# Running a batch's output stage in pieces between later batches' attention tiles

## The diff under test

Stage 3 of batches 0 to 5 is cut into pieces that run between attention tiles: batch b's pieces start at tile 110 + 64 b and are spread over 63 tiles. They share one PSUM bank (psX). In those pieces x * sigmoid(1.702 x) is made of three instructions, half of x (ACT), a tanh (ACT) and a multiply (DVE), where one ACT instruction stood before; the last two batches keep that one. Batch 6 has its first pieces between the last tiles; its rest and batch 7 follow the tiles. A tile's neighbours are now four heads of one query block, so that one bias buffer holds four heads of a query block; v is multiplied once per eight tiles, with 256 query rows where there were 512. Turned tiles have three PSUM banks where they had four, and two buffers of eight tiles in SBUF. POOL adds the mask for all but one of a batch's 16 blocks (more are left to PE in the first 28). The weights of stage 3 are loaded and split earlier, one piece in 14 tiles where it was 32.

```diff
 KR = HD * NP3
-
 UNITS = B * H
 N = UNITS * NT
-NB, NP, NS, EARLY, MORE = 5, 8, 3, 5, 21
+NQ, GT, ST = N // 4, 16, 64
+NB, NS = 5, 3
 NH = 4
-LAG, XLAG, PSTEP, CLAG, SLAG, FIRST = 4, 1, 4, 2, 12, 20
-
-ON_PE = (3, 8, 13)
-
-ALONE, BY_PE = 25, 6
+LAG, FIRST = 4, 20
+
+BY_PE = 6
+
+ALONE = 25
 FIRST_TILES = 3
-EARLY_C = 486
-
-QK_STEP, ROWS_AT = 6, (184, 248, 312, 376, 440)
+QK_AT, ROWS_AT = (3, 7), (30, 38, 46, 54, 62)
+LOAD_W, STEP_W, SPLIT_W = 24, 14, 11
+
+
+C0 = 110
+PRJ_AT, TURN_AT = (0, 1, 3, 4), (11, 14)
+UP_AT = ((17, 18), (20, 21), (24, 25), (27, 28), (30, 32), (34, 35), (37, 38), (40, 41))
+DOWN_AT = ((44, 45, 46, 48), (49, 50, 51, 52), (54, 56, 57, 58), (59, 60, 61, 62))
+OS_AT = (53, 63)
+LOOPED = B - 2
 NR = 32
 MIX = [1, 1, 1, 1, 1, 2, 2, 1, 1, 1, 1, 1, 1, 1, 0]
-SIDE_A, SIDE_END, SIDE_C = (1, 3), (0, 1, 1, 1, 2, 2, 2, 2), (1, 2, 3)
+SIDE_A, SIDE_END = (1, 3), (0, 1, 1, 1, 2, 2, 2, 2)
 PI = 3.1415925
-
-
 class Port:
...
 def on_pool(u):
-    return u >= BY_PE and u % 16 not in ON_PE
-
-
-
-DIVIDE = [u for u in range(UNITS) if on_pool(u)][-2]
+    return u >= BY_PE and (u % 16 not in (3, 7, 11, 15) if u < 28 else u % 16 != 8)
...
+def pv_at(n):
+
+    if n in (FIRST, FIRST + 1):
+        return n - FIRST
+    return (n - 13) // 8 if n > FIRST + 1 and n % 8 == 5 else None
+
+
+def batch_at(n, o):
+
+    b, r = divmod(n - C0 - o, ST)
+    return b if r == 0 and 0 <= b < B - 1 and (b < LOOPED or o <= 16) else None
...
             def scores(n):
-                u, t = divmod(n, NT)
-                b, h = divmod(u, H)
-                g = u // 8
-                s = psS[n % NS][:, :]
+                Q, j = divmod(n, 4)
+                b, s = n // ST, n // GT
+                t = Q % NT
+                ps = psS[n % NS][:, :]
                 P.wait_ge(v_max, n - NS + 1)
-                if not on_pool(u):
+                if not on_pool(Q):
                     P.wait_ge(a_mb, NT * (b + 1))
                     P.wait_ge(v_idb, 1)
-                    e.matmul(s, idb[:, :], mb[b % 2][:, t, :], start=True, stop=False)
-                P.wait_ge(d_q[g % 2][h % 8 // 2], 32 * (g // 2 + 1))
-                e.matmul(s, qs[g % 2][:, h % 8, t * 128:(t + 1) * 128], ks[g % 2][:, h % 8, :], start=on_pool(u), stop=True).then_inc(p_sc, 1)
+                    e.matmul(ps, idb[:, :], mb[b % 2][:, t, :], start=True, stop=False)
+                P.wait_ge(d_q[s % 2][j // 2], 32 * (s // 2 + 1))
+                e.matmul(ps, qs[s % 2][:, j, t * 128:(t + 1) * 128], ks[s % 2][:, j, :], start=on_pool(Q), stop=True).then_inc(p_sc, 1)
...
-            def context(gi, kk):
-                b = gi // 4
-                a, v = evacs(16 * gi + 15)
+            def context(w):
+                gi, i = divmod(w, 2)
+                b, hg = divmod(gi, 4)
+                a, v = evacs(8 * w + 7)
                 P.wait_ge(a_ev, a)
                 P.wait_ge(v_ev, v)
                 P.wait_ge(d_vb[b % 2], 16 * (b // 2 + 1))
                 P.wait_ge(a_cv, gi)
                 P.wait_ge(v_vz, 1)
-                for g in range(4):
-                    u = 4 * gi + g
-                    ins = e.matmul(psV[32 * g:32 * g + VW, :], vs[b % 2][:, kk, u % H, :], pt[u % NP][:, kk, :], start=kk == 0, stop=kk == NT - 1)
-                if kk == NT - 1:
-                    ins.then_inc(p_pv, 1)
+                for kk in range(NT):
+                    for g in range(4):
+                        ins = e.matmul(half_bank(psV[32 * g:32 * g + VW, :], i), vs[b % 2][:, kk, 4 * hg + g, :], pt[w % 2][:, g, kk, :], start=kk == 0, stop=kk == NT - 1)
+                ins.then_inc(p_pv, 1)
+
...
+            def up(b, m, kks, bank):
+                ms = slice(m * 128, (m + 1) * 128)
+                P.wait_ge(g_cw, 5)
+                P.wait_ge(v_lTl, NK * (b + 1))
+                if b < LOOPED:
+                    P.wait_ge(a_x1, NM * b + m)
+                for kk in kks:
+                    for j, (a, c) in enumerate(((0, 0), (0, 1), (1, 0))):
+                        ins = e.matmul(bank[:, :], wl["1"][a][:, kk, ms], lT[c][:, kk, :], start=kk == 0 and j == 0, stop=kk == NK - 1 and j == 2)
+                if kks[-1] == NK - 1:
+                    ins.then_inc(p_up, 1)
+
...
+            def third_stage(n):
+                b, o = divmod(n - C0, ST)
+                if n < C0 or b == LOOPED and o > 16:
+                    return
+                if o in PRJ_AT:
+                    project(b, PRJ_AT.index(o), psX)
+                if o in TURN_AT:
+                    kk = TURN_AT.index(o)
+                    P.wait_ge(v_res, NT * (b + 1))
+                    turn_l(b, kk, psX, hl)
+                for m in range(NM):
+                    if o in UP_AT[m]:
+                        kk = UP_AT[m].index(o)
+                        up(b, m, (kk,), psX)
+                for t in range(NT):
+                    if o in DOWN_AT[t]:
+                        i = DOWN_AT[t].index(o)
+                        down2(b, t, (2 * i, 2 * i + 1), psX)
             def attention(n):
+                nonlocal scored
                 if n == 0:
                     P.wait_ge(v_qr, 4 * (B - 2))
                 if n == 19:
                     P.wait_ge(v_v, NT * B)
-                if n < N:
-                    scores(n)
-                if 0 <= n - LAG < N:
+                w = pv_at(n)
+                if scored <= n:
+                    scores(scored)
+                    scored += 1
+                if n >= LAG:
                     turn_p(n - LAG)
-                for kk in range(NT):
-                    m = n - LAG - CLAG - PSTEP * kk
-                    if 0 <= m < N and m % 16 == 15:
-                        context(m // 16, kk)
-
-
...
+            for m in range(4, NM):
+                P.wait_ge(a_gel2, m - 3)
+                up(b, m, both, ups[m % 4])
+                if m == 5:
+                    context(8 * B - 1)
+            sum_banks = [psT[0].rearrange("p t q -> p (t q)"), psT[1].rearrange("p t q -> p (t q)")]
+            prj_banks = [psT[2].rearrange("p t q -> p (t q)"), psS[0]]
+            every = tuple(range(NM))
             P.wait_ge(a_ev, evacs(N - 1)[0])
             P.wait_ge(v_ev, evacs(N - 1)[1])
+            for t in range(NT - 1):
+                down2(b, t, every, sum_banks[t // 2])
+            P.wait_ge(a_gel2, NM)
             for t in range(NT):
-                project(0, t)
-            while at <= N + LAG + CLAG + 3 * PSTEP - 1:
-                attention(at)
-                at += 1
+                project(B - 1, t, prj_banks[t // 2])
+            down2(b, NT - 1, every, sum_banks[1])
+            b = B - 1
+            for kk in range(NK):
+                turn_l(b, kk, (psX, psS[1])[kk], hl7)
+            P.wait_ge(v_res, NT * B)
+            ups = [psS[2], prj_banks[0], prj_banks[1]]
+            for m in range(NM):
+                P.wait_ge(a_gel2, NM + m - 2)
+                up(b, m, both, ups[m % 3])
             for t in range(NT):
-                project(1, t)
-            turn_l(0)
-            for b in range(B):
-                for m in range(NM):
-                    up(b, m)
-                if b + 2 < B:
-                    for t in range(NT):
-                        project(b + 2, t)
-                for t in range(NT - 1):
-                    down2(b, t)
-                if b + 1 < B:
-                    turn_l(b + 1)
-                down2(b, NT - 1)
-
-
+                P.wait_ge(v_os, 2 * b - 1 + t // 2)
+                down2(b, t, every, (sum_banks[0], sum_banks[0], sum_banks[1], psS[1])[t])
...
+            def halved(b, m):
+
+                k = NM * b + m
+                P.wait_ge(p_up, k + 1)
+                P.wait_ge(g_b1, 1)
+                P.wait_ge(v_fTl, k - 1)
+                e.activation(chf[m % 2][:, :], psX[:, :], ACT.Identity, bias=b1h[:, m:m + 1], scale=0.5).then_inc(a_x1, 1)
+
+            def tanh(b, m):
+                k = NM * b + m
+                P.wait_ge(a_x1, k + 1)
+                P.wait_ge(p_lT, NK * (b + 1))
+                P.wait_ge(v_f, k - 1)
+                e.activation(th[m % 2], chf[m % 2][:, :], ACT.Tanh, scale=1.702).then_inc(a_th, 1)
+
+            def high_f(b, m):
+                if b == 0:
+                    P.wait_ge(d_p[1][0], PT * B // 2)
+                    P.wait_ge(d_p[1][1], PT * B // 2)
+                P.wait_ge(v_f, NM * b + m + 1)
+                P.wait_ge(p_dn, NT * b)
+                copy(fT[0][:, m, :], chf[m % 2][:, :], a_fTh)
+
...
+            def scaled(b, m):
+                P.wait_ge(a_th, NM * b + m + 1)
+                e.scalar_tensor_tensor(out=chf[m % 2][:, :], in0=th[m % 2], scalar=1.0, in1=chf[m % 2][:, :], op0=ALU.add, op1=ALU.mult).then_inc(v_f, 1)
+
+            def low_f(b, m, f):
+                P.wait_ge(a_fTh, NM * b + m + 1)
+                low(fT[1][:, m, :], f, fT[0][:, m, :], v_fTl)
+
...
+                for kk in range(NK):
+                    if o == TURN_AT[kk] + 2:
```

(272 more changed lines are left out.)

427 lines of the change are left out of this document (153 added, 274 removed).

## The program it belongs to

```python
# stage 1, with the weights of the batch's expert
h  = gelu(x @ Wi[e] + bi[e])                      # 256 -> 1024
y  = layernorm(h @ Wo[e] + bo[e] + x) * gamma[e] + beta[e]
x  = layernorm(y) * (1 + scale) + shift           # scale, shift from the timestep
q, k, v = x @ Wq + bq, x @ Wk + bk, x @ Wv + bv   # 16 heads of 16 columns
# stage 2: attention, 16 heads, 512 x 512 scores, with a bias read from HBM (128 MB in all) and a mask
scores = (q / 4) @ k.T + bias;  scores[mask] = -inf
ctx = softmax(scores) @ v
# stage 3
x  = x + ctx @ Wo + bo
h  = layernorm(x) * g2 + beta2
f  = h @ W1 + b1                                  # 256 -> 1024
out = x + (f * sigmoid(1.702 * f)) @ W2 + b2
```

## Baseline

| | before |
|---|---|
| median of 3 runs | 1005.61 us (1004.97 to 1007.13) |
| the profiled execution | 1005.74 us, span 1004.0 us |
| PE busy | 974.0 us, 97% of the span |
| DVE busy | 840.3 us, 84% |
| ACT busy | 748.7 us, 75% |
| POOL busy | 690.3 us, 69% |
| DMA | 275.26 MB, mean 274 GB/s |
| granted PE clock | full speed in every slice |

### Its profile

How to read it: one execution, slowest core, us unless ns; L and a number is a source line. 1 busy time by engine, 2 the same in 40 slices (tenths; PEclk the granted TensorE clock), 3 DMA queues, 4 the chain that set the end, 5 groups by cost and what they waited for, 6 DMA issues and landing times.

```text
span 1004.0 us, 19634 instructions
## 1 busy us (share of the span) xinstructions
PE 974.0 (97%) x6680; PEld 735.0 (73%) x6746; DVE 840.3 (84%) x1984; ACT 748.7 (75%) x1234; POOL 690.3 (69%) x365
## 2 busy tenths in 40 slices
PE   8999999999899999999999999999999899999998
PEld 6879988999665566565665656666565699999898
DVE  6699999997969999999999999999999665555653
ACT  7754575546689999999999999999999544444444
POOL 2666766765167988989999899898988734444210
PEclk9999999999999999999999999999999999999999
DMA  8748879879999999999999999999998422221001
GB/s 276 275 132 284 261 256 315 299 250 325 374 302 403 405 388 387 402 403 369 387 364 365 366 361 392 377 353 365 346 354 263 138 86 78 71 69 42 22 23 42
DMA packets 141412, 275.26 MB, mean 274 GB/s; under 512 B 19954, under 2 KB 76018, under 8 KB 141186
## 3 DMA queue, kind: packets, MB, share of 16 engines
q1 hardware_dynamic: 140882, 273.93, 77.1%
q10 hardware_dynamic: 432, 0.07, 0.0%
HBM read 222.03 MB, written 51.92 MB: 273 GB/s over the span
## 4 chain that ended last, share of the span: by engine, by line
PE 62%; ACT 29%; DVE 5%; issue 2%; DMA 1%; POOL 0%; SPq 0%; DVEq 0%; ACTq 0%; POOLq 0%
PE psH L619 17%; ACT t_bt L957 16%; PE psO L619 16%; PE psT L735 11%; ACT t_pt L847 8%; PE psS L724 5%; PE psV L748 5%; PE psQ L619 4%; PE psA L619 2%; PE psS L722 1%; ACT t_mb L979 1%; ACT t_cv L847 1%; DVE t_y L1105 1%; ACT t_chf L1022 1%; ACT t_cTh L847 1%
## 5 line engine op out<-in xcount | busy, mean ns | idle before, releaser
L1508 POOL TENSOR_TENSOR t_bt<-t_bt,t_mb 128x1024 f32<-128x1024 f32 x198 | 418.6, 2151 | 44.6 <-DMA t_bt<-in_fside_Bx16xSxS 44.6
L1289 DVE CUSTOM_DVE_ANT_0 t_bt<-psS,t_bt 128x512 f32<-128x512 f32 x512 | 337.7, 686 | 26.4 <-PE psS L724 24.0
L957 ACT ACTIVATE t_bt<-t_bt,t_nm 128x512 f32<-128x512 f32 x512 | 347.3, 725 | 4.5 <-DVE t_nm L1289 4.5
L735 PE MATMUL psT<-t_idf,t_bt 128*128 128x128 f32 x2048 | 309.2, 274 | 8.4 <-ACT t_bt L957 6.9
L735 PEld LDWEIGHTS psT<-t_idf,t_bt 128*128 128x128 f32 x2048 | 249.6, 141 | 69.4 <-ACT t_bt L957 20.6
L724 PE MATMUL psS<-t_ks,t_qs 128*128 128x512 bf16 x466 | 177.2, 380 | 2.8 <-issue 2.5
L847 ACT ACTIVATE t_pt<-psT 128x512 f32<-128x512 f32 x268 | 160.5, 599 | 21.5 <-PE psT L735 21.0
L1299 DVE COPY t_pt<-psT 128x512 f32<-128x512 f32 x244 | 167.4, 686 | 2.6 <-PE psT L735 2.6
L748 PE MATMUL psV<-t_pt,t_vs 128*17 128x512 f32 x1024 | 134.1, 598 | 0.0
L724 PEld LDWEIGHTS psS<-t_ks,t_qs 128*128 128x128 bf16 x512 | 49.9, 97 | 85.3 <-DVE t_nm L1289 83.4
L884 ACT ACTIVATE psH<-psH,t_bi 128x512 f32<-128x512 f32 x64 | 42.3, 662 | 71.5 <-PE psH L619 68.4
(11 more groups left out here) (185 smaller groups left out, 1943.2 us busy)
## 6 DMA issues: line engine op xcount, KB each, us to landing
t_bt<-in_fside_Bx16xSxS SPq DMA_DIRECT2D x256, 512.0 KB, 7.4
sc_qk<-t_parts SPq DMA_DIRECT2D x64, 384.0 KB, 6.3
t_qs<-sc_qk SPq DMA_DIRECT2D x64, 256.0 KB, 6.2
t_ks<-sc_qk SPq DMA_DIRECT2D x64, 256.0 KB, 7.3
t_wo_f<-in_L_cond_Wo SPq DMA_DIRECT2D x8, 1024.0 KB, 6.5
sc_qk<-t_parts SPq DMA_DIRECT2D x32, 256.0 KB, 8.3
t_wi_f<-in_L_cond_Wi SPq DMA_DIRECT2D x7, 1024.0 KB, 8.7
sc_v<-t_v SPq DMA_DIRECT2D x8, 544.0 KB, 7.9
```

Of the source, the lines that this page charges most:

```text
L735: ins = e.transpose(psT[turned_bank(n)][:, kk, :], bt[u % NB][:, t, kk * 128:(kk + 1) * 128], idf[:, :])
L957: e.activation(p, p, ACT.Exp, bias=nm[:, n % NR:n % NR + 1], scale=-1.0).then_inc(a_exp, 1)
L1289: e.tensor_tensor_reduce(bt[u % NB][:, t, :], s, bt[u % NB][:, t, :], -1.0, 3.0e38, ALU.add, ALU.min, nm[:, n % NR:n % NR + 1]).then_inc(v ...
L1508: e.tensor_tensor(bt[u % NB][:, hs, :], bt[u % NB][:, hs, :], mb[b % 2][:, hs, :], ALU.add).then_inc(g_M, 1)
```

## On the chip

New time over old: 1.121, so slower.

| | before | after |
|---|---|---|
| median | 1005.5 us | 1130.05 us |
| ratio after / before, 95% interval | | 1.121 (1.1162 to 1.1258) |
| span of the profiled execution | 1004.0 us | 1119.4 us |
| DVE's score instruction of the last attention tile starts at | 775.2 us | 1039.5 us |
| from there to the end | 228.8 us | 79.9 us |

The change makes the kernel 12% slower. One of the four runs after (1139.67 us) was in a slower state of the chip; medians count such runs, ratios leave them out. The end is shorter by 149 us, as it was meant to be, but the stretch of the 512 attention tiles, which starts at 254 us in both kernels, has grown from 521 to 786 us.

A forecast was written before the change was run, and what follows sets the result against it. DVE, 96% busy, was to set the pace between the attention tiles; 1005.6 - 160 (removed from the end) + 138 (back between 384 tiles) + 8 (rest) = 992 us. It predicted 991 us, range 966 to 1018 us.

The forecast's parts named there:

- the pieces leave the end: End of the kernel: stage 3 of six batches, 26.7 us each, is removed from there, 160 us in all.
- the price of DVE's added instructions: Attention loop: DVE brings 15.5 us plus eight multiplies at about 0.8 us, 22 us beside 60 us: 82 us per batch.
- PE's slack: Attention loop: without its waits PE needs about 0.72 us a tile and stays near 75 us per batch.
- one sum for a whole batch: Attention loop: DVE, 96% busy, sets the pace: 85.4 us per batch, 1.335 us a tile, 138 us more over 384 tiles.
- 8 us for the rest: Batch 6's first pieces and the last batch's longer exposed chain (context, division, norm) add about 8 us.
- the forecast pace: Tiles with stage 3 pieces between them: 1.335 us a tile, 0.36 more than before.
- The strongest way to the other side: Attention loop: four in-order engines wait for one another through shared banks; 1.40 us a tile, 1017 us; chance of slower 0.23.

## Afterwards

### Why the prediction was wrong

The main cause of the slowdown is that six batches of stage 3 cost 220 us between the attention tiles (the tiles take 786 us with these pieces and 566 us with them left out), where they had cost 160 us at the end. Two things raise that cost, and both were measured: DVE's instructions that read two SBUF tensors are held by POOL's mask adds (59 us less with those adds reduced to one column), and PE has hardly any time to spare in attention (41 us less with two thirds of the looped up and down products, those with W1 and W2, left out; 106 us less with both). The rest of the 115 us by which the span grew is 45 us that attention itself lost and 11 us of a longer end: 60 + 45 + 11 = 116 us, within rounding.

1. **Right: the pieces leave the end.** The forecast took 160 us off the end. What remains there for two batches takes 80 us; before, the end took 229 us, so 69 us would be left after 160.

2. **Wrong: the price of DVE's added instructions.** The forecast gave DVE 82 us of work per batch, pricing the new multiply (half of x times a tanh plus 1) and the low part of an operand at 0.8 us from stage 3 of the kernel before. That stage has POOL at 39% of the time, and the 0.8 us was already a mean of two cases: the low part's median there is 0.69 us, its longest 2.45 us. Between the tiles POOL is busy 74% of the time, and the DVE instructions that read two SBUF tensors wait for its adds: the multiply, the low part and the norm take 1.25, 1.09 and 1.36 us, and 0.69, 0.68 and 0.48 us with the adds cut to one column. DVE's work per batch was 90.8 us. With that cut it was 78.6 us, so the count of instructions was right and their price under a busy POOL was not. The cut also empties POOL's queue, so the 59 us need not all be the hold; that the hold itself goes with the adds is shown by the durations, also where the masks were moved to PE with nothing left out (684 and 481 ns).

3. **Wrong: PE's slack.** The forecast took the time in which PE's weight loads waited for DVE off PE's time and came to 0.72 us a tile and 75 us per batch (its own rows give (195.92 - 36.0) / 205 = 0.78 us). But the loads waited while matmuls went on, so there was little to take off: in the kernel before, the timeline of PE shows a load that waited 0.85 us for DVE, up to 453.56 us, while eight products with v ran from 452.58 to 453.63 us. All of the 36 us of such waits from 400 to 600 us fell in time in which a matmul ran by the profile, which models their ends.

```profile
452.58 1.05 PE L748 MATMUL psV<-t_pt,t_vs 128*17 128x512 f32 x8
...
453.56 0.10 PEld L722 LDWEIGHTS psS<-t_mb,t_idb 128*128 128x128 bf16 x1 [0.85 <-DVE t_nm L1289]
```

The timeline of PE in the kernel after, where nothing holds it for two tiles:

```profile
1020.47 0.39 PE L686 MATMUL psS<-t_ks,t_qs 128*128 128x512 bf16 x1
1020.70 0.60 PE L697 MATMUL psT<-t_idf,t_bt 128*128 128x128 f32 x4
1021.13 0.38 PE L686 MATMUL psS<-t_ks,t_qs 128*128 128x512 bf16 x1
1021.35 0.60 PE L697 MATMUL psT<-t_idf,t_bt 128*128 128x128 f32 x4
1021.79 0.38 PE L686 MATMUL psS<-t_ks,t_qs 128*128 128x512 bf16 x1
...
1023.33 1.92 PE L711 MATMUL psV<-t_pt,t_vs 128*17 128x256 f32 x32 [0.21 <-DVE t_pt L1335]
```

Score to score is 0.66 us at full clock, and the product with v adds 1.92 / 8 = 0.24 us: 0.90 us a tile. With 26.7 us of stage 3 that is 84 us per batch, not 75, before any wait. With the masks moved from POOL to PE, which gives PE one more matmul in 60 of a batch's 64 tiles, PE was 98% busy and a batch again took 101 us: the hold was gone, and PE had no room for the matmuls that replaced the adds.

4. **Wrong: one sum for a whole batch.** The forecast spread each engine's work evenly and let DVE run at 96%. In the change DVE is 97 to 98% busy during the norm and the up products, and 68% busy during the down products, where PE is at 100%. With DVE at 91 us of a batch and PE at 84 us, each stretch takes about as long as its own slowest engine, and the batch took 101 us. The runs separate the stretches: from start to start of the score instruction, batches 1 to 5 took 72.8 us in the mean for the first 44 of their 64 tiles (projection, norm, up products) and 28.0 us for the last 20 (down products). With the adds cut to one column it was 63.6 and 28.8 us, with two thirds of the looped products left out 73.4 and 21.9 us, with the masks on PE 69.5 and 32.3 us: each cut helped only where it relieved the engine that set the pace.

5. **Wrong: 8 us for the rest.** The forecast gave that to batch 6's first pieces and the last batch's chain. But attention without any piece of batches 0 to 5 took 566 us against 521 us: it was 14 us behind the kernel before at tile 142, 23 us at tile 462 and 44 us at the last tile. POOL sets 0.996 us a tile there, since it has the masks of 15 blocks in 16 instead of 13; the first 130 us of attention already lag (101 tiles were scored by 384 us, against 112 before); and when batch 6's first pieces come, three POOL operations of 2.3 us each stand in front of mask adds, so that only 8 tiles were scored from 780 to 800 us, with POOL busy all of the time. The last was read from the trace alone; why the start lags was not tried. In the change itself batch 0 adds to this: its 64 tiles took 111 us, those of the next five batches 97 to 105 us. This step alone would have undone the gain: with both the adds and the products cut the tiles ran at the forecast pace from 612 to 900 us (1.324 us), and the kernel still took 1023.6 us.

The strongest way to the other side that the prediction named, engines that wait for one another in order at 1.40 us a tile, had the right sign. It was too mild (1.574 us was measured), and it did not name the hold. PE's granted clock fell to 0.95 in the change between 612 and 900 us. The fall lies mostly in the stretch of the norm (0.86 from 516 to 540 us, 1.00 in the two stretches behind it), where PE is 74% and DVE 97% busy; so most of the loss is not the clock's, but what it cost there no run separates.

### What to carry to other kernels

Before work is moved under a stage that looks as if one engine had room, count what that engine must do there instruction by instruction, start to start, in a place where nothing holds it; time in which weight loads wait is not time in which matmuls do. Price moved DVE instructions by their operands: here those with two SBUF inputs took 0.48 to 0.69 us with POOL's adds cut or moved, and 1.09 to 1.36 us beside a POOL that was busy 74% of the time, while those with one input in PSUM kept their price. And add up the engines' work per stretch, not per batch: the sum of the slowest engine of each stretch came nearest to what was measured here.

### What the runs showed of the hardware that was not expected

- POOL's hold on DVE need not end with each POOL instruction. With adds of 128x1024 the longest of the looped DVE instructions lasted 2.61 us, about one add of 2.15 us and its own time; with adds of 128x256, issued without a gap, one lasted 12.77 us, through the rest of the run of adds, though half of the 48 instructions of its kind took 0.83 us or less. The Trainium skill, page "SBUF — State Buffer", section "SBUF: two separate sides", states that whichever engine starts first keeps the shared port pair for the whole instruction; here the measurement goes further than that.
- The hold was seen on DVE instructions with two SBUF tensors as inputs only. The residual, which takes one from PSUM and one from SBUF, never took over 0.49 us for 256 columns in the same loop, and the score instruction, also with one of each, never over 0.69 us.
- Cutting an add of 128x1024 in four raised POOL's time for it from 2.2 to 2.5 us: 24 adds of 128x256 in a run without a gap took 15.09 us, 0.63 us each. The kernel with the adds so cut took 1175.4 us, 45 us more than the change.
